# Joining small loads to large ones, taking the first group's values ahead of its queries, and scaling query rows in place of x, in an eight-core attention block

## The chip, the cores and the metric

The kernel runs on 8 cores of one Trainium2 chip. Each core handles one of the 8 batch elements and exchanges nothing with the others. The metric is device time in microseconds of the slowest core; lower is better.

## The reference, cut to what matters

```python
# per batch element: x (128, 512), ctx (128, 512), mask (128, 128); H = 32 heads of DH = 128
h = layernorm(x)                               # eps 1e-5, no weight
n = rmsnorm(h) * ln_weight                     # eps 1e-5
q, k, v = n @ w_q.T, ctx @ w_k.T, ctx @ w_v.T  # (128, 4096) each
score = q_h @ k_h.T + position_bias[h]         # masked with -inf, softmax, masked with 0
attn  = softmax(score) @ v_h                   # heads joined to (128, 4096)
x     = x + h + attn @ w_out.T
z     = layernorm(x)                           # top-1 router over 8 experts of rank 16
x     = x + lora(z)
```

All four weight matrices are float32, 8 MB each, and every core reads all of them.

## The kernel before

**Tiles and groups.** The 32 heads go in 8 groups (g) of 4, so a group has 512 columns of each of k, q, v and 512 rows of the output weight o. The contraction over 512 is cut in 4 blocks of 128. A unit is one weight load: in group 0, and for one late o group, one block of 128 x 512 (256 KB), else two blocks, 128 x 1024 (512 KB). There are 72 units. `step_order` (L50 to L70) writes out one list, STEPS, of units and of the steps between them, and each engine walks this one list with its own part of the work; the index of a unit in UNITS is its number m.

**Splitting.** To get float32 precision from matmuls in a reduced format, every weight unit is split in a high part (a cast, `round_unit`, on ACT L331 or POOL L290) and a low part (raw minus high, `low_unit`, on DVE L451 or POOL L281). `project` (L599) then makes three matmuls of 512 columns a block: L612, L613, L614. Raw units have 14 slots, the split ones 8. SP loads a unit when the low part of the unit 14 before it is done; a unit's high part waits for its load and, from unit 8 on, for PE to have used the unit 8 before it.

**Who splits what, and when.** `pool_rounds` (L90) gives POOL the high parts of all v and o units of blocks 2 and 3 from group 1 on, and those of FIRST_POOL_HIGHS; FIRST_POOL_LOWS names POOL's low parts. `ahead` (L106) turns HIGHS_AHEAD and LOWS_AHEAD into the units that an engine splits at the step of unit n: all up to reach(n) = n + a + 1, not included, where a is the largest lead of the pairs whose first number is at most n. At a step, ACT first rounds those units and then, if it is the last unit of k or q, copies the projected rows from PSUM (`move_rows`, L340); the values are copied at turn_q (`move_values`, L347).

**Group 0.** PE's list: k0, k1, turn_x, k2, k3, q0 to q3, turn_k, v0, v1, turn_q, v2, v3, scores. A turn is four 128 x 128 transposes on PE; ACT copies the result out of PSUM (`move_turned`, L354). Scores go to DVE (`shift_scores`, L462), ACT takes the exponential (`exps`, L359), DVE norms the probabilities (`norm_probs`, L468 to L472), and PE turns them and makes the heads (L708). `masked_bias` on POOL (L275) adds mask and bias first.

**x.** `norm_x` (L494) takes the statistics (L497, L498), lets ACT take the root (L392), does four short steps (L488 to L491), scales and shifts x to x_norm (L505), and PE turns that (L667). ACT and DVE split the turned x while multiplying ln_weight per partition (L386, L512).

**Loads.** All are issued by SP: ct_in (context, transposed), raw 0, ln_scale, x_in, raw 1 and so on; mask_in and the bias of group 0 go behind unit 7 (q3).

**Router.** At the end of group 6, POOL adds four blocks of the router's weights (L318 to L321) behind a high part that it rounds, and PE sums them over partitions (L677); PE's next work, group 7's k, stands behind this.

## Time and profile before

| | us |
|---|---|
| median of 3 runs | 146.03 |
| lowest and highest | 145.48, 146.54 |
| span of the profiled execution (core 5, the slowest) | 143.8 |
| spans of all cores in it | 142.2 to 143.8 |

The span runs from a core's first instruction to its last; the time of a run also holds what lies around that. No time of its own is given for the profiled execution. Times in the rows are counted from the start of the core's span. PE is TensorE (PEld its weight loads), DVE VectorE, ACT ScalarE, POOL GpSimd, SP the engine that issues loads.

### The profile page before, as it was taken

The page shows a single profiled execution, that of the slowest core. Times are in us where ns is not written, and L with a number is a line of the kernel's source. Part 1 is how long each engine was busy: PE and PEld are TensorE (multiplying, and loading weights), DVE is VectorE, ACT ScalarE, POOL GpSimd, SP SyncE. Part 2 cuts the span into 40 slices and gives each one's busy share as a digit, 9 for nine tenths or more (in the row PEclk, how much of TensorE's full clock was granted, in tenths as well). Part 3 has the DMA queues.
Part 4 walks back from the last instruction along what each step waited for, and adds up shares of the span by engine and source line. Part 5 has one row for each costly group of instructions (what it writes and reads, how often), then busy time and mean ns, then how long its engine had stood idle before and what let it go on. Part 6 is the DMA issues. An engine that isn't in the chain of part 4 may idle for free.

```text
span 143.8 us, 2146 instructions; the slowest of 8 cores (142.2 to 143.8 us)
## 1 busy us (share of the span) xinstructions
PE 129.2 (90%) x673; PEld 105.5 (73%) x673; DVE 121.1 (84%) x229; ACT 98.4 (68%) x192; POOL 48.0 (33%) x46
## 2 busy tenths in 40 slices
PE   5828998899899989989998999999999499999892
PEld 5616786678687868777886888888887388987870
DVE  0369587999979998999979997999999999397672
ACT  4355598897597776779695798679897266494340
POOL 3014607039016802340252059004405969200000
PEclk9975799999999999999999999999999999999999
DMA  4889999999999999999999999999999960000002
GB/s 140 151 301 312 321 319 306 359 333 337 316 343 320 273 302 328 318 346 336 350 351 329 354 328 326 302 291 308 341 323 313 300 254 19 0 0 5 0 0 73
DMA packets 12683, 37.13 MB, mean 258 GB/s; under 512 B 1664, under 2 KB 1920, under 8 KB 12672
## 3 DMA queue, kind: packets, MB, share of 16 engines
q1 hardware_dynamic: 12672, 37.00, 79.4%
q8 instruction: 5, 0.08, 0.3%
q14 instruction: 6, 0.05, 0.1%
HBM read 36.73 MB, written 0.26 MB: 257 GB/s over the span
## 4 chain that ended last, share of the span: by engine, by line
DVE 41%; PE 21%; DMA 16%; issue 8%; ACT 7%; POOL 5%; SPq 1%; DVEq 0%; POOLq 0%
DVE low L451 28%; DMA raw<-in_weights 12%; DMA x_in<-in_x 4%; ACT probs L359 4%; DVE probs L472 4%; PE project_bank L612 3%; PE project_bank L614 3%; PE project_bank L613 3%; ACT high L331 3%; POOL high L290 3%; DVE factor L468 2%; DVE heads_low L477 2%; PE heads_bank L708 1%; POOL router_part L319 1%; POOL router_part L318 1%
## 5 line engine op out<-in xcount | busy, mean ns | idle before, releaser
L451 DVE TENSOR_TENSOR low<-raw,high 128x1024 fp32r<-128x1024 f32 (+1 forms) x70 | 85.2, 1255 | 7.1 <-ACT high L331 6.1
L331 ACT CAST high<-raw 128x1024 fp32r<-128x1024 f32 (+1 forms) x54 | 50.2, 950 | 7.8 <-DMA raw<-in_weights 7.8
L290 POOL TENSOR_SCALAR high<-raw 128x1024 fp32r<-128x1024 f32 (+1 forms) x18 | 25.3, 1404 | 65.9 <-DMA raw<-in_weights 62.9
L612 PE MATMUL project_bank<-high,ct_high 128*128 128x512 f32 x64 | 27.8, 435 | 4.1 <-DVE low L451 4.0
L614 PE MATMUL project_bank<-high,ct_low 128*128 128x512 f32 x64 | 25.8, 403 | 0.0
L613 PE MATMUL project_bank<-low,ct_high 128*128 128x512 f32 x64 | 25.7, 402 | 0.0
L359 ACT ACTIVATE probs<-probs,neg_max 128x128 f32<-128x128 f32 x32 | 12.5, 391 | 9.6 <-DVE neg_max L462 9.6
L612 PEld LDWEIGHTS project_bank<-high,ct_high 128*128 128x128 f32 x64 | 12.5, 195 | 7.7 <-DVE low L451 5.8
L275 POOL TENSOR_TENSOR probs<-bias_in,mask_add 128x512 f32<-128x512 f32 x8 | 15.6, 1946 | 0.0
L614 PEld LDWEIGHTS project_bank<-high,ct_low 128*128 128x128 f32 x64 | 12.4, 195 | 2.9
L613 PEld LDWEIGHTS project_bank<-low,ct_high 128*128 128x128 f32 x64 | 12.5, 196 | 1.9
L612 PE MATMUL project_bank<-high,xt_high 128*128 128x512 f32 x32 | 12.8, 400 | 0.1
L614 PE MATMUL project_bank<-high,xt_low 128*128 128x512 f32 x32 | 12.5, 390 | 0.0
L613 PE MATMUL project_bank<-low,xt_high 128*128 128x512 f32 x32 | 12.5, 390 | 0.0
L624 PE MATMUL out_bank<-high,heads_high 128*128 128x512 f32 x28 | 12.2, 436 | 0.0
L625 PE MATMUL out_bank<-low,heads_high 128*128 128x512 f32 x28 | 11.0, 394 | 0.0
L628 PE MATMUL out_bank<-high,heads_low 128*128 128x512 f32 x28 | 9.5, 407 | 1.3 <-DVE heads_low L477 1.2
L685 PEld LDWEIGHTS score_bank<-k_t,q_t 128*128 128x128 f32 x64 | 8.3, 191 | 0.6
L708 PEld LDWEIGHTS heads_bank<-probs_t,values 128*128 128x128 f32 x64 | 8.3, 191 | 0.6
L685 PE MATMUL score_bank<-k_t,q_t 128*128 128x128 f32 x64 | 8.5, 275 | 0.0
L708 PE MATMUL heads_bank<-probs_t,values 128*128 128x128 f32 x64 | 8.4, 274 | 0.0
L374 ACT CAST heads_high<-heads_bank 128x512 fp32r<-128x512 f32 x8 | 4.7, 588 | 4.8 <-PE heads_bank L708 4.8
(113 smaller groups left out, 183.4 us busy)
## 6 DMA issues: line engine op xcount, KB each, us to landing
raw<-in_weights SPq DMA_DIRECT2D x56, 512.0 KB, 17.7
raw<-in_weights SPq DMA_DIRECT2D x16, 256.0 KB, 7.6
bias_in<-in_bias SPq DMA_DIRECT2D x8, 256.0 KB, 16.7
router_sb<-in_router SPq DMA_DIRECT2D x1, 272.0 KB, 15.7
ct_in<-in_ctx_t SPq DMA_DIRECT2D x1, 256.0 KB, 2.8
x_in<-in_x SPq DMA_DIRECT2D x1, 256.0 KB, 5.9
lora_sb<-in_lora_b SPq DMA_DIRECT2D x1, 256.0 KB, 19.7
out<-y SPq DMA_DIRECT2D x2, 128.0 KB, 1.8
```

The source lines that it names most:

```text
L275: nc.gpsimd.tensor_tensor(probs[:, g % 2], bias_in[:, g % 2], mask_add[:].unsqueeze(1).to_broadcast([P, GH, S]), ALU.add).then_inc(bias_ma ...
L290: nc.gpsimd.tensor_scalar(high[:, m % SPLIT_SLOTS, columns(m)], raw[:, m % RAW_SLOTS, columns(m)], 1.0, 0.0, ALU.mult, ALU.add).then_inc(p ...
L331: nc.scalar.copy(high[:, m % SPLIT_SLOTS, columns(m)], raw[:, m % RAW_SLOTS, columns(m)]).then_inc(act_high, 1)
L359: nc.scalar.activation(probs[:, g % 2, j, :], probs[:, g % 2, j, :], ACT.Exp, bias=neg_max[:, j:j + 1], scale=-1.0, accum_out=sums[:, j:j ...
L451: nc.vector.tensor_tensor(low[:, n, cols], raw[:, m % RAW_SLOTS, cols], high[:, n, cols].bitcast(F32), ALU.subtract).then_inc(dve_low, 1)
L612: nc.tensor.matmul(project_bank(w, g)[:], rows_high[:, c, :], w_high, start=(c == 0), stop=False)
L613: nc.tensor.matmul(project_bank(w, g)[:], rows_high[:, c, :], w_low, start=False, stop=False)
L614: last = nc.tensor.matmul(project_bank(w, g)[:], rows_low[:, c, :], w_high, start=False, stop=(c == C - 1))
L624: nc.tensor.matmul(out_bank[:], heads_high[:, g % 2, head(j)], w_high, start=(g == 0 and j == 0), stop=False)
L625: nc.tensor.matmul(out_bank[:], heads_high[:, g % 2, head(j)], w_low, start=False, stop=False)
L685: last = nc.tensor.matmul(score_place(j), q_t[:, head(j)], k_t[:, head(j)], start=True, stop=True)
L708: last = nc.tensor.matmul(heads_bank[:, head(j)], values[:, g % 2, head(j)], probs_t[:, head(j)], start=True, stop=True)
```

## The change

ln_weight rides behind the context in one load (2064 bytes a partition), issued by ACT instead of SP, and the mask rides behind x (2176 bytes a partition). In group 0 the order is k, v, q instead of k, q, v, with k's turn after v and q's turn after q, right ahead of the scores; the bias of group 0 is loaded behind q1. x is only centred before its turn; its row scale (one number per row) is worked out later and multiplied in when the query rows are copied out of PSUM, in every group. POOL takes other units of group 0, and the leads at the start are shorter. The rest of the list is as before.

```diff

@@ -37,7 +37,7 @@
...
-FIRST_UNITS = 2
+FIRST_UNITS = 1
...
@@ -54,7 +54,7 @@
...
     k, q, v = ([(w, 0, c, 1) for c in range(C)] for w in "kqv")
-    order = k[:2] + [("turn_x",)] + k[2:] + q + [("turn_k", 0)] + v[:2] + [("turn_q", 0)] + v[2:] + [("scores", 0)]
+    order = k[:2] + [("turn_x",)] + k[2:] + v + [("turn_k", 0)] + q + [("turn_q", 0), ("scores", 0)]
     for g in range(1, NG):
...
@@ -80,11 +80,11 @@
...
 POOL_HIGHS = {("v", 2), ("o", 2)}
-FIRST_POOL_HIGHS, FIRST_POOL_LOWS = {5, 9, 13}, {2, 6}
-HIGHS_AHEAD, LOWS_AHEAD = ((0, 3), (6, 4), (32, 5)), ((0, 2), (8, 3), (28, 4))
+FIRST_POOL_HIGHS, FIRST_POOL_LOWS = {9, 13}, {1, 3, 5, 7}
+HIGHS_AHEAD, LOWS_AHEAD = ((0, 2), (2, 3), (6, 4), (32, 5)), ((0, 1), (2, 2), (8, 3), (28, 4))
...
@@ -131,9 +131,9 @@
...
         high, low = sb("high", [P, SPLIT_SLOTS, UNIT], F32R), sb("low", [P, SPLIT_SLOTS, UNIT], F32R)
-        ct_in = sb("ct_in", [P, C, S])
+        ctx_ln_in = sb("ctx_ln_in", [P, C * S + C])
         ct_high, ct_low = sb("ct_high", [P, C, S], F32R), sb("ct_low", [P, C, S], F32R)
-        x_in, x_norm, base = sb("x_in", [P, D]), sb("x_norm", [P, D]), sb("base_rows", [P, D])
+        x_mask_in, x_centred, base = sb("x_mask_in", [P, D + S // 4]), sb("x_centred", [P, D]), sb("base_rows", [P, D])
         xt_high, xt_low = sb("xt_high", [P, C, S], F32R), sb("xt_low", [P, C, S], F32R)
...
@@ -226,6 +226,9 @@
...
+        ct_in, ln_scale = ctx_ln_in[:, 0:C * S], ctx_ln_in[:, C * S:]
+        x_in, mask_in = x_mask_in[:, 0:D], x_mask_in[:, D:].bitcast(U8)
         y_cols = [slice(i * D // 2, (i + 1) * D // 2) for i in range(2)]
...
@@ -244,14 +247,11 @@
...
-            sp.dma_start(ct_in[:], ctx_t).then_inc(ctx_loaded, 16)
             for m, unit in enumerate(UNITS):
...
                 if m == 0:
-                    sp.dma_start(ln_scale[:], ln_weight).then_inc(ln_scale_loaded, 16)
-                    sp.dma_start(x_in[:], x).then_inc(x_loaded, 16)
-                if unit == ("q", 0, 3, 1):
-                    sp.dma_start(mask_in[:], mask).then_inc(mask_loaded, 16)
+                    sp.dma_start(x_mask_in[:], x_mask).then_inc(x_loaded, 16)
+                if unit == ("q", 0, 1, 1):
                     load_bias(0)
...
@@ -306,7 +306,7 @@
...
                             low_unit(m)
-                if step == ("v", 0, 1, 1):
+                if step == ("q", 0, 1, 1):
                     pool.wait_ge(mask_ready, 1)
...
@@ -337,7 +337,13 @@
...
                     act.wait_ge(turned, 2 * g - 1 if w == "k" else 2 * g)
-                nc.scalar.copy(rows[:], project_bank(w, g)[:]).then_inc(moved, 1)
+                if w == "q":
+                    if g == 0:
+                        act.wait_ge(row_scale_ready, 1)
+                    nc.scalar.activation(rows[:], project_bank(w, g)[:], ACT.Identity, scale=small[:, 5:6]).then_inc(moved, 1)
+                else:
+                    nc.scalar.copy(rows[:], project_bank(w, g)[:]).then_inc(moved, 1)
...
@@ -374,12 +380,12 @@
...
+            act.dma_start(ctx_ln_in[:], ctx_ln).then_inc(ctx_loaded, 16)
             act.wait_ge(ident_ready, 1)
...
-                act.wait_ge(ln_scale_loaded, 16)
                 for c in range(C):
...
@@ -392,10 +398,9 @@
...
             act.wait_ge(ctx_loaded, 16)
-            nc.scalar.copy(ct_high[:], ct_in[:]).then_inc(ctx_high_ready, 1)
+            nc.scalar.copy(ct_high[:].rearrange("p c s -> p (c s)"), ct_in).then_inc(ctx_high_ready, 1)
             for m in range(FIRST_UNITS):
                 round_unit(m)
-            root(0)
             for step in STEPS:
...
@@ -403,17 +408,18 @@
...
                         move_rows(step[0], step[1])
-                    if step[:3] == ("v", NG - 1, 2):
-                        move_values(NG - 1)
+                    if step[0] == "v" and step[1] in (0, NG - 1) and UNIT_NO[step] == LAST_UNIT_NO[step[:2]]:
+                        move_values(step[1])
                 elif step[0] in ("turn_k", "turn_q"):
...
                         nc.scalar.activation(warm[:, 1:2], ident[:, 0:1], ACT.Exp)
-                    if step[0] == "turn_q" and step[1] < NG - 1:
+                    if step[0] == "turn_q" and 0 < step[1] < NG - 1:
                         move_values(step[1])
...
                     high_x()
+                    root(0)
                 elif step[0] == "scores":
...
@@ -490,19 +496,23 @@
...
-            def norm_x():
+            def centre_x():
...
                 dve.wait_ge(x_loaded, 16)
-                then(nc.vector.bn_stats(stats[:, 0, :], x_in[:]))
+                then(nc.vector.bn_stats(stats[:, 0, :], x_in))
                 then(nc.vector.bn_aggr(mean_var[:], stats[:, 0, :]))
+                nc.vector.tensor_scalar(x_centred[:], x_in, mean, None, ALU.subtract).then_inc(x_centred_ready, 1)
                 then(nc.vector.tensor_scalar(v, var, EPS, None, ALU.add))
                 nc.vector.scalar_tensor_tensor(v_both, v, EPS, var, ALU.mult, ALU.add).then_inc(square_ready, 1)
-                low_unit(1)
+            def scale_x():
                 dve.wait_ge(root_ready, 1)
-                for ins in inverse_root(both, root_both, v_both, spare_both):
-                    then(ins)
-                nc.vector.tensor_scalar(x_norm[:], x_in[:], mean, both, ALU.subtract, ALU.mult).then_inc(x_normed, 1)
+                then(nc.vector.reciprocal(both, root_both))
+                then(nc.vector.scalar_tensor_tensor(spare_both, both, v_both, both, ALU.mult, ALU.mult))
+                then(nc.vector.tensor_scalar(spare_both, spare_both, -0.5, 1.5, ALU.mult, ALU.add))
+                nc.vector.tensor_tensor(both, both, spare_both, ALU.mult).then_inc(row_scale_ready, 1)
...
@@ -521,27 +531,28 @@
...
                 then(nc.vector.scalar_tensor_tensor(base_shift, mean, -1.0, one, ALU.mult, ALU.mult))
-                then(nc.vector.tensor_scalar(base[:], x_in[:], one, base_shift, ALU.mult, ALU.add))
+                then(nc.vector.tensor_scalar(base[:], x_in, one, base_shift, ALU.mult, ALU.add))
             def make_mask():
-                dve.wait_ge(mask_loaded, 16)
-                nc.vector.tensor_scalar(mask_add[:], mask_in[:], 1.0, MASKED, ALU.subtract, ALU.mult).then_inc(mask_ready, 1)
+                nc.vector.tensor_scalar(mask_add[:], mask_in, 1.0, MASKED, ALU.subtract, ALU.mult).then_inc(mask_ready, 1)
             dve.wait_ge(ctx_high_ready, 1)
-            nc.vector.tensor_tensor(ct_low[:], ct_in[:], ct_high[:].bitcast(F32), ALU.subtract).then_inc(ctx_low_ready, 1)
+            nc.vector.tensor_tensor(ct_low[:].rearrange("p c s -> p (c s)"), ct_in, ct_high[:].rearrange("p c s -> p (c s)").bitcast(F32),
+                                    ALU.subtract).then_inc(ctx_low_ready, 1)
             low_unit(0)
-            norm_x()
+            centre_x()
             for step in STEPS:
...
                             low_unit(m)
-                    if step == ("k", 0, 2, 1):
-                        low_x()
-                    if step == ("q", 0, 3, 1):
+                    if step == ("v", 0, 0, 1):
+                        scale_x()
                         make_mask()
...
                         residual()
+                elif step[0] == "turn_x":
+                    low_x()
                 elif step[0] == "scores":
...
@@ -662,9 +673,9 @@
...
             def turn_x():
-                pe.wait_ge(x_normed, 1)
+                pe.wait_ge(x_centred_ready, 1)
                 for c in range(C):
-                    last = nc.tensor.transpose(turned_x(c), x_norm[:, head(c)], ident[:])
+                    last = nc.tensor.transpose(turned_x(c), x_centred[:, head(c)], ident[:])
                     if c % 2:
...
@@ -776,20 +787,20 @@
...
     x, context, mask = np.asarray(x), np.asarray(ctx_4096), np.asarray(mask_BxSxS2_bk0)
+    ln_weight = np.asarray(L0_xattn_ln_weight).reshape(C, P).T
     shared = {
...
         "bias": np.asarray(L0_xattn_position_bias).reshape(NG, GH, S, S).transpose(0, 2, 1, 3),
-        "ln_weight": np.asarray(L0_xattn_ln_weight).reshape(C, P).T,
         "router": np.concatenate([np.asarray(L0_ffn_A).reshape(E * R, C, P), np.asarray(L0_ffn_route_w).reshape(E, C, P)]).transpose(2, 1, 0),
...
     by_core = [
-        {"x": np.ascontiguousarray(x[b]), "ctx_t": np.ascontiguousarray(context[b].reshape(S, C, P).transpose(2, 1, 0)),
-         "mask": np.ascontiguousarray(mask[b]), **shared}
+        {"x_mask": np.concatenate([x[b], np.ascontiguousarray(mask[b]).view(np.float32)], axis=1),
+         "ctx_ln": np.concatenate([context[b].reshape(S, C, P).transpose(2, 1, 0).reshape(P, C * S), ln_weight], axis=1), **shared}
         for b in range(B)
     ]
-    names = ("x", "ctx_t", "weights", "mask", "bias", "ln_weight", "router", "lora_b")
+    names = ("x_mask", "ctx_ln", "weights", "bias", "router", "lora_b")
     nc = bacc.Bacc("TRN2", target_bir_lowering=False, num_devices=B)
...
```

## Rows read from the trace of the kernel before

**Rows 1.** Page: busy us, share, instructions; then DMA in tenths, 40 slices

```profile
PE 129.2 (90%) x673; PEld 105.5 (73%) x673; DVE 121.1 (84%) x229; ACT 98.4 (68%) x192; POOL 48.0 (33%) x46
...
DMA  4889999999999999999999999999999960000002
```

**Rows 2.** Timeline, PE: start, us, line, tiles; heads(0), heads(3), heads(5)

```profile
32.89 1.05 PE L708 MATMUL heads_bank<-probs_t,values 128*128 128x128 f32 x8
...
79.48 1.05 PE L708 MATMUL heads_bank<-probs_t,values 128*128 128x128 f32 x8
...
107.65 1.05 PE L708 MATMUL heads_bank<-probs_t,values 128*128 128x128 f32 x8
```

**Rows 3.** Windows: stretch, busy us of each engine, granted clock, DMA share, GB/s

```profile
30.00:76.00 46.00, 43.90 (x229) 35.59 (x228) 43.33 (x68) 35.35 (x65) 17.20 (x11) 1.00 1.00 327
76.00:106.00 30.00, 29.35 (x161) 24.78 (x160) 28.56 (x47) 23.77 (x44) 9.20 (x6) 1.00 0.99 322
```

**Rows 4.** Timeline ahead of the router's sum; brackets: idle before, what ended it

```profile
109.67 2.07 POOL L290 TENSOR_SCALAR high<-raw 128x1024 fp32r<-128x1024 f32 x1 [7.34 <-DMA raw<-in_weights]
...
112.05 1.05 PE L685 MATMUL score_bank<-k_t,q_t 128*128 128x128 f32 x8
...
115.15 0.50 PE L677 MATMUL heads_bank<-router_part,ones 128*128 128x136 f32 x2 [2.04 <-POOL router_part L321]
```

**Rows 5.** Core 4: span and clock; timeline, heads(0), heads(3), router's sum

```profile
core 4: 142.4 us, clock 0.960
...
33.97 1.05 PE L708 MATMUL heads_bank<-probs_t,values 128*128 128x128 f32 x8
...
79.99 1.05 PE L708 MATMUL heads_bank<-probs_t,values 128*128 128x128 f32 x8
...
113.68 0.50 PE L677 MATMUL heads_bank<-router_part,ones 128*128 128x136 f32 x2
```

**Rows 6.** Windows of core 5 at the start, columns as in rows 3

```profile
3.50:5.50 2.00, 2.00 (x11) 1.86 (x9) 1.02 (x2) 1.24 (x2) 0.00 (x0) 1.00 0.70 46
8.00:20.00 12.00, 9.52 (x33) 7.18 (x34) 10.03 (x23) 8.08 (x18) 4.82 (x4) 0.72 0.96 314
10.00:15.00 5.00, 4.52 (x12) 3.32 (x13) 4.86 (x13) 2.90 (x8) 2.73 (x3) 0.50 0.95 303
```

**Rows 7.** DMA view of core 4: packets started in 4 to 5, in 5 to 5.5

```profile
DMA packets 10, 0.02 MB, mean 20 GB/s; under 512 B 0, under 2 KB 0, under 8 KB 10
...
DMA packets 120, 0.08 MB, mean 166 GB/s; under 512 B 80, under 2 KB 80, under 8 KB 120
```

**Rows 8.** Timeline of core 5, 5 to 13 us

```profile
5.17 0.69 DVE L451 TENSOR_TENSOR low<-raw,high 128x512 fp32r<-128x512 f32 x1 [0.29 <-ACT high L331]
...
8.07 0.69 DVE L497 BATCH_NORM_STATS2 stats<-x_in 128x6 f32<-128x512 f32 x1 [2.20 <-DMA x_in<-in_x]
...
10.05 0.80 PE L612 MATMUL project_bank<-high,ct_high 128*128 128x512 f32 x1 [3.17 <-DVE low L451]
...
10.19 1.29 POOL L281 TENSOR_TENSOR low<-raw,high 128x512 fp32r<-128x512 f32 x1 [8.30 <-ACT high L331]
...
11.53 0.55 DVE L505 TENSOR_SCALAR x_norm<-x_in,mean_var,small 128x512 f32<-128x512 f32 x1
...
12.13 0.69 PE L667 MATMUL turn_bank<-ident,x_norm 128*128 128x128 f32 x2 [0.43 <-DVE x_norm L505]
```

**Rows 9.** Timeline of core 5, ACT from 18 us; then DVE

```profile
18.85 0.59 ACT L340 COPY q_rows<-project_bank 128x512 f32<-128x512 f32 x1
...
25.38 1.06 ACT L331 CAST high<-raw 128x1024 fp32r<-128x1024 f32 x1 [0.73 <-DMA raw<-in_weights]
...
26.47 0.28 DVE L462 CUSTOM_DVE_ANT_0 probs<-score_bank,probs 128x128 f32<-128x128 f32 x1
```

**Rows 10.** Chain that ended last, in order of time: one of q1's matmuls

```profile
16.59 0.23 PE project_bank L612
```

More of the change, by code:

```diff
@@ L118, in lows_at, with build @@
     return ahead(n, LOWS_AHEAD)
-def build(nc, x, ctx_t, weights, mask, bias, ln_weight, router, lora_b, out):
+def build(nc, x_mask, ctx_ln, weights, bias, router, lora_b, out):
     with ExitStack() as ctx:
@@ L143, in build @@
         bias_in = sb("bias_in", [P, 2, GH, S])
-        mask_in, mask_add = sb("mask_in", [P, S], U8), sb("mask_add", [P, S])
+        mask_add = sb("mask_add", [P, S])
         ident = sb("ident", [P, P])
-        ln_scale = sb("ln_scale", [P, C])
         router_sb, lora_sb = sb("router_sb", [P, C, E * R + E]), sb("lora_sb", [E * R, D])
@@ L167, in build @@
         bias_loaded = [sem(f"bias_loaded{i}") for i in range(2)]
-        ctx_loaded, x_loaded, ln_scale_loaded, mask_loaded = sem("ctx_loaded"), sem("x_loaded"), sem("ln_scale_loaded"), sem("mask_loaded")
+        ctx_loaded, x_loaded = sem("ctx_loaded"), sem("x_loaded")
         router_loaded, lora_loaded = sem("router_loaded"), sem("lora_loaded")
@@ L174, in build @@
         dve_low, pool_low = sem("dve_low"), sem("pool_low")
+        row_scale_ready = sem("row_scale_ready")
         square_ready, root_ready = sem("square_ready"), sem("root_ready")
-        x_normed, x_turned, xt_high_ready, xt_low_ready = sem("x_normed"), sem("x_turned"), sem("xt_high_ready"), sem("xt_low_ready")
+        x_centred_ready, x_turned, xt_high_ready, xt_low_ready = sem("x_centred_ready"), sem("x_turned"), sem("xt_high_ready"), sem("xt_low_ready")
         ones_ready, router_part_ready = sem("ones_ready"), sem("router_part_ready")
```

## The prediction

> **What bounds the kernel now.** Read the page first, for busy shares and tenths. [rows 1] PE is busy 90% and DVE 84% of the 143.8 us, and the DMA row reads 8 or 9 from the third slice to about 115 us. Three resources run nearly full at once, so the question is which of them binds where.
>
> Then the marks of PE's progress in the timeline. The first matmul of heads(g) comes once a group [rows 2]: heads(0) at 32.89, heads(3) at 79.48, heads(5) at 107.65. The first three groups take 15.53 us each, the last two 14.08. In those two PE is busy 29.35 of 30 us [rows 3]; 14.08 us is PE's own pace, and the first three groups carry 3 x 1.45 = 4.35 us of waiting on PE. The window of 30 to 76 shows only 2.10 us of PE idle; a matmul's end is modelled, so short waits vanish in it, and I go by the marks. From 30 to 76 us DVE is busy 43.33 of 46 us [rows 3]: 2.67 us idle. From heads(5) to the end of scores(6) PE takes 5.45 us (107.65 to 113.10), and it starts the router's sum at 115.15, after 2.04 us of waiting for POOL [rows 4], whose chain starts at a DMA landing (its cast at 109.67 sat idle for 7.34 us before it) and takes 5.4 us. The tail from there is 28.7 us and untouched by the change: 115.15 + 28.68 = 143.83. Core 4 has the same tail from 113.68 without the wait, to 142.4 [rows 5].
>
> So the early part hands gains and losses on only through three gates: DMA landings, slack (4.35 us on PE, 2.67 on DVE), and the router's sum. Core 4 shows how well slack takes up a delay: its heads(0) starts at 33.97, 1.08 behind core 5, its heads(3) at 79.99, 0.51 behind [rows 5], and it ends 1.4 us before core 5.
>
> **The start, by windows and the DMA view.** The stream of core 5 moves 46 GB/s from 3.5 to 5.5 us, against 314 from 8 to 20 [rows 6]. The hole costs 2.0 x (1 - 46/314) = 1.7 us; with its edges I take 1.9. On core 5 the 16-byte packets of ln_scale follow raw 0 just then, which makes them the first suspect. But core 4 moves 20 GB/s from 4 to 5 us and starts 10 packets there, none under 512 bytes; its small ones come after 5.0 us [rows 7]. There the hole is in the middle of a weight load. I read it as something that all cores meet at that time, and that stays when ln_scale goes.
>
> **The change part by part.**
>
> *Loads joined.* ln_scale (2 KB) and mask_in (16 KB) lose their own transfers; their bytes are 0.06 us of a stream at 314 GB/s [rows 6], and SP saves two issues. Bounds: 0 if the hole stays, 1.9 us earlier landings if ln_scale's packets made it. I take 0, the nearer to core 4's row. ct_in goes out by ACT's queue beside raw 0, so both may land when raw 0 does, and ct_high and high 0 then stand in one row on ACT; a first matmul up to 1.0 us later is hidden, as PE waits 3.17 us for unit 1 after it [rows 8]. The Trainium skill ("DMA: Bandwidth & Descriptors", "Queues, rings and completion order") says that a DMA engine takes turns between queues packet by packet, which would be this sharing; no row of before shows two load queues.
>
> *x only centred.* x is there at 8.07, and its turn starts at 12.13 [rows 8]. Now come the statistics of 0.69, some 0.4 for the aggregate with its gaps, and a subtraction of 0.55 (the length of the x_norm it replaces): 9.7. The root and the four short DVE steps move behind v0's lows; they fit between group 0's lows (below), 0 on the chain, 1.6 us if they did not. PE however has k1 ahead of the turn, and k1's low is POOL's now: 1.29 us where DVE took 0.69. k1 started at 10.05 and starts at 10.65, ends at 12.3, and the turn runs 12.3 to 13.4: 0.2 later. While landings stay, the early x buys nothing. DVE sheds two lows (POOL does four where it did two), 1.4 us. The row scale turns q_rows' COPY of 0.59 us [rows 9] into an ACTIVATE: between 0 and that length again, each group; PE runs two other turns and a v half between the copy and its reader, so I take 0.
>
> *Values before queries.* PE, a unit being three matmuls 0.23 us apart [rows 10], or 0.43 at the slow clock: k2, k3 to 15.8; v0 from 16.05 (its low comes after low_x); v1 17.3; v2 17.95; v3 18.95 to 19.65 (its low is POOL's, 17.5 to 18.9); k's turn to 20.3; q0 to q3 behind DVE's lows of units 8 to 11, to 22.9. scale_x sits ahead of low 8 on DVE and is in these numbers.
>
> *The wait this brings.* ACT's list is static: at unit n's step it first rounds the units that HIGHS_AHEAD names, then moves rows. q3 was unit 7 and had only unit 11 ahead of its copy, so q_rows was copied at 18.85 [rows 9]. q3 is unit 11 now, reach(11) is 16, and ACT rounds unit 15 first, which isn't in POOL's sets. ACT starts unit 15's cast at 25.38, straight from its landing, after 0.73 us of idling for it [rows 9]. So q_rows is copied from 26.46 to 27.05, though PE has the queries at 22.9. Behind it wait PE's turn_q; ACT's q_t and then its table load, beside the scores; PE's scores, with all units of group 1 queued behind them, since v2 and v3, which stood between turn_q and the scores, are gone from there; and DVE's shift of the scores.
> PE is idle from 22.9 to 27.1. In before, a hole of 3.17 us up to 10.05 is followed by a granted clock of 0.50, the 1.2 GHz level, over 10 to 15 us [rows 6, 8]. I count the slow rate until some 32 us: turn_q 1.1 (as x's turn, 12.13 to 13.24) to 28.2; q_t 0.6 to 28.85; scores 2.1 (1.05 at full rate [rows 4]) to 31.0; k's first half 1.75 to 32.75; three more halves of 6 x 0.23 = 1.37 to 36.85; two turns 0.9 to 37.75; v's first half to 39.1; heads(0) at 39.25, 6.35 us late. If the clock had not fallen it would be 37.1, if it stayed down longer 40.5. DVE starts to shift the scores at 30.0 and ends at 31.5, where it started at 26.47 [rows 9] and took 0.9: 4.1 late.
>
> *What is left at the end.* PE at its own pace: 39.25 + 5 x 14.08 + 5.45 = 115.1 at the router's sum. POOL's chain is tied to a landing and stays ready at 115.1. So core 5 goes on at 115.15 as before; core 4, which went on at 113.68, moves to about 115, an end at 143.8. DVE agrees: 4.1 less the 2.67 it can recover is 1.4 late at 76 us, inside PE's 2.0. The 6.35 us are eaten by 4.35 of slack and the 2.04 of the router's wait. Not all slack can be used (core 4 gave back half of its 1.08), so I add 0.4: span 144.2. For the profiled execution only its span, 143.8, is shown; the median of the runs is 146.03, which is 2.2 more, and I keep that difference: **146.4 us**.
>
> **Rivals.**
> *The hole goes with ln_scale (faster).* For it: on core 5 the small packets and the hole coincide. Against: core 4 [rows 7]. Everything tied to a landing comes 1.9 earlier: unit 15 at 23.5, heads(0) at 37.35, PE at the router's sum at 113.2, POOL ready at 113.2, span 113.2 + 28.7 = 141.9; with 0.2 of unusable slack 142.1, that is **144.3 us**. The Trainium skill ("DMA: Bandwidth & Descriptors", "Specifications") asks for at least 512 bytes a transfer and says that below it the engine reads, modifies and writes; by that rule ln_scale's 16-byte rows are the dear ones, and this rival is what would follow.
> *DVE cannot recover (slower).* From 30 to 76 us DVE is 94% busy [rows 3]. If its idle time there is latency between DVE and ACT and no slack, the late shift of the scores, 4.1 us, reaches the router: scores(6) end at 113.10 + 4.1 = 117.2 where PE went on at 115.15, + 2.05, **148.1 us**. It decides as soon as heads(3) is more than 4 us late. Against: core 4's rows.
> *The wait for unit 15 does not come*, and nothing else changes: 146.0, inside the forecast's range.
>
> **Chances.** Forecast 0.42 (the last case with it), the hole goes 0.34, DVE cannot recover 0.24. The unknown terms reach from -1.9 (landings) to +2.05 (slack), with some 0.2 around them: 143.9 to 148.2; the forecast's own range is 145.6 to 147.3. A measurement of this kernel tells about 1%, 1.46 us, from no change. 144.3 is just beyond that, so a part of the first rival is "same": faster 0.30, same 0.44, slower 0.26.
>
> **What would show it.** Right: a hole between 3.5 and 5.5 us still; x's turn at 12 to 13 us; q_rows behind unit 15's cast, at 26 to 27; PE idle over 3 us between q3 and turn_q; heads(0) near 39, heads(3) near 81.5; little or no wait ahead of the router's sum. Wrong: no hole, unit 1 landed before 7 us (first rival); heads(3) past 83 (second); q_rows copied by 23.5 (my reading of ACT's list).

## The result, and the profile after

The changed kernel takes 153.96 us (median, 153.10 to 155.07) against 145.75 (145.26 to 146.54) for the kernel before beside it: ratio 1.057 [1.0514, 1.0627]. The forecast was 146.4, in a range of 145.6 to 147.3, and with every unknown term against it 148.2; it was wrong. Some executions of any of these programs are longer by more than 1.5%, often at a lower granted clock on some cores: ratios leave them out, and a core of a profile that ran at a clock below 0.86 is not read.

The view of all cores shows that none of them escaped (142.2 to 143.8 us before):

```profile
core 2: 151.2 us, clock 0.932
core 3: 151.3 us, clock 0.962
...
core 5: 147.3 us, clock 0.986
```

Timeline of the slowest core, 3, ScalarE and then TensorE, to be set against [rows 9]:

```profile
23.35 1.05 ACT L331 CAST high<-raw 128x1024 fp32r<-128x1024 f32 x1 [1.74 <-DMA raw<-in_weights]
24.95 1.05 ACT L331 CAST high<-raw 128x1024 fp32r<-128x1024 f32 x1 [0.56 <-DMA raw<-in_weights]
25.91 0.68 ACT L344 ACTIVATE q_rows<-project_bank,small 128x512 f32<-128x512 f32 x1
...
26.64 0.66 PE L672 MATMUL turn_bank<-ident,q_rows 128*128 128x128 f32 x4 [3.65 <-ACT q_rows L344]
27.98 2.07 PE L696 MATMUL score_bank<-k_t,q_t 128*128 128x128 f32 x8 [0.68 <-ACT q_t L360]
...
39.61 1.05 PE L719 MATMUL heads_bank<-probs_t,values 128*128 128x128 f32 x8
```

Two roundings straight from their landings stand ahead of the query rows (18.85 on core 5 before, 25.91 on core 3 now). TensorE idles 3.65 us for them, the scores run at half rate (2.07 us for 1.05), and heads(0) starts at 39.61. The forecast said 39.25, for these same reasons.

The same core 75 us later, TensorE and then VectorE:

```profile
113.09 1.05 PE L719 MATMUL heads_bank<-probs_t,values 128*128 128x128 f32 x8
...
119.60 1.22 PE L639 MATMUL out_bank<-high,heads_low 128*128 128x512 f32 x2 [2.70 <-DVE heads_low L483]
120.62 1.91 PE L696 MATMUL score_bank<-k_t,q_t 128*128 128x128 f32 x8
122.32 0.62 PE L688 MATMUL heads_bank<-router_part,ones 128*128 128x136 f32 x2
...
113.74 0.15 DVE L494 RECIPROCAL small<-small 128x1 f32<-128x1 f32 x1
...
115.20 0.55 DVE L534 TENSOR_SCALAR base_rows<-x_mask_in,small 128x512 f32<-128x512 f32 x1
115.78 3.17 DVE L457 TENSOR_TENSOR low<-raw,high 128x1024 fp32r<-128x1024 f32 x2
118.87 0.68 DVE L483 TENSOR_TENSOR heads_low<-heads_bank,heads_high 128x512 fp32r<-128x512 f32 x1
```

heads_low of group 5 is the low part of that group's heads, which the output projection on TensorE needs. In VectorE's list, whose order is fixed, it stands behind residual() (113.74 to 115.75) and the low parts of units 59 and 60 (3.17 us). TensorE waits 2.70 us (2.70 or 2.71 on all eight cores), its clock falls again, and the router's sum comes at 122.32, with no wait for GpSimd any more (2.04 us in [rows 4]). The windows of core 3, columns as in [rows 3], show that second fall, which came on cores 2, 3 and 4 (0.69, 0.84, 0.69); on the other five the granted clock stayed at 1.00 over this stretch after the same wait:

```profile
76.00:115.00 39.00, 38.96 (x204) 31.98 (x203) 35.94 (x62) 31.35 (x61) 14.88 (x11) 1.00 0.99 322
115.00:126.00 11.00, 8.30 (x37) 6.85 (x36) 10.65 (x22) 4.79 (x14) 1.30 (x3) 0.84 0.16 65
```

Start times by the same rows of every core give the account, mean of the eight cores in us:

| | before | after | later by |
|---|---|---|---|
| heads(0) | 33.14 | 38.59 | 5.45 |
| heads(3) | 79.47 | 82.84 | 3.37 |
| heads(5) | 107.77 | 111.85 | 4.08 |
| router's sum | 114.06 | 120.30 | 6.24 |
| span | 142.8 | 149.5 | 6.7 |

2.1 us are absorbed in three groups, 0.7 are lost again in two, and 2.2 more between heads(5) and the router's sum. That last stretch took 8.0 us where the clock held and 9.2 where it fell, and the tail behind it 30.3 us on cores 2 and 4 where it took 28.7 to 29.0 on the others. The marks of further runs below are read the same way.

The wait itself is not new. In the kernel before, cores 2, 3 and 6 already stood 1.26, 1.26 and 1.32 us for heads_low of group 5, behind the same residual(); this is core 2:

```profile
112.58 0.73 PE L628 MATMUL out_bank<-high,heads_low 128*128 128x512 f32 x2 [1.26 <-DVE heads_low L477]
```

The forecast was worked out on cores 5 and 4, where it did not show.

### The profile page after: what moved, and what is told of

The parts are those of the page before. It is cut to its first block, busy times and chain, and to the rows that moved or that the text cites. A ratio compares the mean times of both kernels' runs of the same rounds, so it can differ in the third digit from the quotient of the medians.

```text
span 151.3 us, 2143 instructions; the slowest of 8 cores (147.3 to 151.3 us)
## 1 busy us (share of the span) xinstructions
PE 133.8 (88%) x673; PEld 108.7 (72%) x673; DVE 122.7 (81%) x227; ACT 99.2 (66%) x193; POOL 43.8 (29%) x47
## 3 DMA queue, kind: packets, MB, share of 16 engines
q1 hardware_dynamic: 12240, 36.74, 74.6%
## 4 chain that ended last, share of the span: by engine, by line
PE 53%; DVE 20%; DMA 9%; SPq 7%; ACT 5%; issue 3%; DVEq 0%
DVE low L457 15%; DMA raw<-in_weights 9%; PE project_bank L623 8%; PE project_bank L624 8%; PE project_bank L625 8%; SPq L241 6%; PE score_bank L696 5%; PE out_bank L639 4%; PE heads_bank L719 4%; PE turn_bank L672 3%; PE out_bank L636 3%; PE out_bank L635 3%; PE probs_bank L706 2%; ACT probs L365 2%; ACT high L331 2%
## 5 line engine op out<-in xcount | busy, mean ns | idle before, releaser
L457 DVE TENSOR_TENSOR low<-raw,high 128x1024 fp32r<-128x1024 f32 (+1 forms) x68 | 88.4, 1340 | 5.8 <-ACT high L331 4.8
L290 POOL TENSOR_SCALAR high<-raw 128x1024 fp32r<-128x1024 f32 (+1 forms) x17 | 23.1, 1357 | 76.1 <-PE project_bank L625 46.2
L623 PE MATMUL project_bank<-high,ct_high 128*128 128x512 f32 x64 | 28.9, 451 | 4.6 <-DVE low L457 4.1
L625 PE MATMUL project_bank<-high,ct_low 128*128 128x512 f32 x64 | 26.5, 414 | 0.0
L624 PE MATMUL project_bank<-low,ct_high 128*128 128x512 f32 x64 | 26.4, 413 | 0.0
L275 POOL TENSOR_TENSOR probs<-bias_in,mask_add 128x512 f32<-128x512 f32 x8 | 12.2, 1523 | 0.0
L696 PEld LDWEIGHTS score_bank<-k_t,q_t 128*128 128x128 f32 x64 | 9.9, 226 | 1.5 <-ACT q_t L360 0.9
L696 PE MATMUL score_bank<-k_t,q_t 128*128 128x128 f32 x64 | 10.3, 314 | 0.7 <-ACT q_t L360 0.7
L344 ACT ACTIVATE q_rows<-project_bank,small 128x512 f32<-128x512 f32 x8 | 5.5, 689 | 7.8 <-PE project_bank L625 7.8
L281 POOL TENSOR_TENSOR low<-raw,high 128x512 fp32r<-128x512 f32 x4 | 5.4, 1352 | 11.2 <-ACT high L331 11.2
```

Of the source, the lines that this page charges most:

```text
L290: nc.gpsimd.tensor_scalar(high[:, m % SPLIT_SLOTS, columns(m)], raw[:, m % RAW_SLOTS, columns(m)], 1.0, 0.0, ALU.mult, ALU.add).then_inc(p ...
L457: nc.vector.tensor_tensor(low[:, n, cols], raw[:, m % RAW_SLOTS, cols], high[:, n, cols].bitcast(F32), ALU.subtract).then_inc(dve_low, 1)
L623: nc.tensor.matmul(project_bank(w, g)[:], rows_high[:, c, :], w_high, start=(c == 0), stop=False)
L624: nc.tensor.matmul(project_bank(w, g)[:], rows_high[:, c, :], w_low, start=False, stop=False)
L625: last = nc.tensor.matmul(project_bank(w, g)[:], rows_low[:, c, :], w_high, start=False, stop=(c == C - 1))
L696: last = nc.tensor.matmul(score_place(j), q_t[:, head(j)], k_t[:, head(j)], start=True, stop=True)
```

## Experiments

**Which part of the change costs.** First the order alone, with the few steps that must go with it:

```diff
-    order = k[:2] + [("turn_x",)] + k[2:] + q + [("turn_k", 0)] + v[:2] + [("turn_q", 0)] + v[2:] + [("scores", 0)]
+    order = k[:2] + [("turn_x",)] + k[2:] + v + [("turn_k", 0)] + q + [("turn_q", 0), ("scores", 0)]
...
-                    if step[:3] == ("v", NG - 1, 2):
-                        move_values(NG - 1)
+                    if step[0] == "v" and step[1] in (0, NG - 1) and UNIT_NO[step] == LAST_UNIT_NO[step[:2]]:
+                        move_values(step[1])
...
```

> The kernel before with the order of the change alone: the first group's values ahead of its queries, with the copy of the values and the mask and bias steps moved as the change moves them; loads, the full normalization of x, the first roundings and the place of the tiles as before. Theory (the order is the part that costs: it is what puts the copy of the query rows behind the roundings of units 14 and 15 in ScalarE's list): turn of the queries over at 26 to 28 us, heads(0) at 38.5 to 41, the router's sum at 118 to 122, time 151 to 155. Rival (the change's first roundings or its row scale on the query rows are needed for the loss): turn of the queries by 24 and a time of at most 148.

Ratio 1.0578 [1.0495, 1.0661]: the order alone brings the whole loss. Its marks (heads(0), heads(3), heads(5), router's sum) are 38.39, 82.70, 111.55, 119.73, as in the changed kernel. Then the opposite, the changed kernel with ScalarE's list turned so that the query rows come first:

```diff
...
+                    late = step in (("q", 0, 2, 1), ("q", 0, 3, 1))
+                    if not late:
...
                         move_rows(step[0], step[1])
+                        if late:
+                            round_unit(14)
...
                         nc.scalar.activation(warm[:, 1:2], ident[:, 0:1], ACT.Exp)
+                        round_unit(15)
```

> The changed kernel, but in group 0 ACT copies the query rows before it rounds units 14 and 15 (14 after the copy, 15 after the turned queries and the table load). Theory 1 (the early wait starts the loss, and the late stall and the fallen clock follow from it): PE idles under 1 us between q3 and turn_q, no slow clock near 25 to 32 us, heads(0) near 35 us instead of 39.6, the 2.7 us stall at o of group 5 shrinks and the clock doesn't fall at 117; time 147 to 149 us. Theory 2 (PE's slower pace and the start are what costs, the wait would be absorbed): heads(0) comes earlier, yet the time stays above 151.

Ratio 1.0017 [0.9971, 1.0063]. heads(0) at 34.35 in the mean, the router's sum at 114.11; the time is even below the 147 to 149 that was expected. With two of ScalarE's instructions moved, the rest of the change costs and gains nothing. The joined loads alone, on the kernel before:

```diff
-            sp.dma_start(ct_in[:], ctx_t).then_inc(ctx_loaded, 16)
+            sp.dma_start(ctx_ln_in[:], ctx_ln).then_inc(ctx_loaded, 16)
...
-                    sp.dma_start(ln_scale[:], ln_weight).then_inc(ln_scale_loaded, 16)
-                    sp.dma_start(x_in[:], x).then_inc(x_loaded, 16)
+                    sp.dma_start(x_mask_in[:], x_mask).then_inc(x_loaded, 16)
...
-                    sp.dma_start(mask_in[:], mask).then_inc(mask_loaded, 16)
```

> The kernel before with the loads joined and nothing else: ln_weight rides with the context, the mask with x, all on SP's queue in the old places. Theory 1 (the hole at 3.5 to 5.5 us isn't from the small load; the joint tile only shifts the tiles behind it by 16 bytes): first units land within 0.5 us of before, matmul spacing 232 ns, time +1 to +2 us (147 to 148). Rival (the hole goes with the 16-byte packets): unit 1 lands by 7 us instead of 8 to 9, time 144.5 or less.

Ratio 1.0024 [0.9972, 1.0075]: the 1 to 2 us more that were expected did not come, nor did the rival's gain. Its windows of core 5, to be set against [rows 6]:

```profile
3.50:5.50 2.00, 2.00 (x11) 1.87 (x9) 0.69 (x1) 0.62 (x1) 0.00 (x0) 1.00 0.77 63
```

The stream still moves only 63 GB/s there, with one packet under 512 bytes in that stretch where the kernel before had 144; over the eight cores it is 63 to 151 GB/s, and was 31 to 168. So ln_scale did not make the hole. The Trainium skill ("DMA: Bandwidth & Descriptors", "Specifications") asks for at least 512 bytes a transfer for line rate and says that below it the engine reads, modifies and writes. Here taking such transfers away is worth nothing that can be measured (1.0024).

**How a late start becomes a late end.** A wait alone, in the kernel before, for the landing of unit 15 and of unit 14:

```diff
+                if w == "q" and g == 0:
+                    pe.wait_ge(slot_loaded[1], 32)
```

That is unit 15; for unit 14 it is `slot_loaded[0]`.

> The kernel before with one wait added: TensorE does not turn the first group's queries before the weights of unit 15 have landed (in the kernel before that landing is at 24.7 to 25.4 us, its turn of the queries at 20). The order of the projections, the loads and ScalarE's list stay as before. Theory (the loss of the change is a late start of the first group's queries and what that sets off, and nothing else of the change is needed): heads(0) ends at 37.5 to 40 instead of 32.9, the groups run at about 14.5 us instead of 14.1, the router's sum comes at 118 to 122 and the time is 151 to 155. Rival (a late start alone is absorbed by the slack that the groups and the router's wait have, and the loss of the change needs its other parts, the joined loads or the order): heads(0) late too, but the router's sum by 116.5 and the time at most 148.5.

> The same wait, but for unit 14 (landing about 22.7 us in the kernel before): a smaller dose, about 2.5 us of delay. Theory that there is a point beyond which a delay is no longer absorbed: heads(0) at 35 to 36, the router's sum at most 1 us later than before, time 145.5 to 147.5. Rival, that every microsecond of delay at the start is paid at the end: time 148 to 150.

Unit 15: marks 39.00, 82.91, 111.80, 119.89, those of the changed kernel again, and times of 151.07 to 153.49, as expected. The ratio is 1.0306 [1.0168, 1.0444], from two executions beside a kernel before that was itself slower on this chip; it lies below the 1.057 of the changed kernel. So the late queries alone bring all of the loss by the marks, and more than half by the ratio. Unit 14: no time is known for it. All six executions took 156.85 to 158.59 us, because in each of them two to six cores ran at a granted clock of 0.81 to 0.85, while none of the 13 of the kernel before beside them did; whether the wait brings that on is not shown. In the profile these are cores 2 and 3 (0.81 from 30 us to the end). The other six have heads(0) at 34.69 to 36.04, the router's sum at 114.5 to 115.5 and spans of 143.2 to 144.2: on them the delay is absorbed. A dose between, the query rows ahead of unit 15 but behind unit 14:

```diff
...
+                    late = step == ("q", 0, 3, 1)
+                    if not late:
...
                         move_rows(step[0], step[1])
+                        if late:
+                            round_unit(15)
```

> The changed kernel with the copy of the first query rows ahead of the rounding of unit 15 alone, still behind that of unit 14: a dose between the changed kernel (turn of the queries at 26.4 to 28.2) and the one with the rows ahead of both (22.8 to 27.0). Theory of a threshold (a first group's heads by about 37 us is absorbed, by 39 it is not): turn of the queries at 25 to 26, heads(0) at 37 to 38.5, cores on both sides of the threshold, time 146 to 151. Rival (in proportion: each microsecond late at the start costs the same at the end): 150 to 152 with all cores alike.

1.0396 [1.0366, 1.0425], 151.3 us, at the upper end of what was expected, and cores on both sides: 142.2 and 142.3 us (heads(0) at 34.87, 34.73) against 147.2 to 149.4 (36.74 to 38.05), and one at 144.7 (37.34). The loss does not grow in proportion to the delay, it jumps. The run with the order alone shows what jumps. Core 4 (142.5 us) and core 3 (148.1 us) are only 0.68 us apart at heads(0), 35.73 and 36.41. VectorE of core 4, then of core 3, from the end of residual():

```profile
107.83 0.55 DVE L524 TENSOR_SCALAR base_rows<-x_in,small 128x512 f32<-128x512 f32 x1
108.41 3.21 DVE L451 TENSOR_TENSOR low<-raw,high 128x1024 fp32r<-128x1024 f32 x2
111.55 0.68 DVE L477 TENSOR_TENSOR heads_low<-heads_bank,heads_high 128x512 fp32r<-128x512 f32 x1
...
112.04 0.55 DVE L524 TENSOR_SCALAR base_rows<-x_in,small 128x512 f32<-128x512 f32 x1
112.62 3.14 DVE L451 TENSOR_TENSOR low<-raw,high 128x1024 fp32r<-128x1024 f32 x2
115.69 0.68 DVE L477 TENSOR_TENSOR heads_low<-heads_bank,heads_high 128x512 fp32r<-128x512 f32 x1
```

At heads(5) TensorE is 1.57 us apart (108.35, 109.92), VectorE 4.2. ScalarE, one softmax earlier, again core 4 and core 3:

```profile
99.49 0.40 ACT L359 ACTIVATE probs<-probs,neg_max 128x128 f32<-128x128 f32 x1 [0.29 <-DVE neg_max L462]
...
101.05 1.99 ACT L331 CAST high<-raw 128x1024 fp32r<-128x1024 f32 x2
...
102.68 0.40 ACT L359 ACTIVATE probs<-probs,neg_max 128x128 f32<-128x128 f32 x1 [2.27 <-DVE neg_max L462]
...
104.24 1.98 ACT L331 CAST high<-raw 128x1024 fp32r<-128x1024 f32 x2
```

On the late core ScalarE idles 2.27 us for VectorE's shift of the scores, and its next rounding, at which VectorE's next low part waits, comes 3.19 us later. VectorE holds up ScalarE, and ScalarE's roundings hold up VectorE: both fall back against TensorE, until heads_low(5) is missing. Where this reaches TensorE is seen one step on, at the turn of the probabilities, on core 4 (heads(4) at 94.27) and core 3 (heads(4) at 95.47):

```profile
105.87 0.39 PE L614 MATMUL project_bank<-high,xt_low 128*128 128x512 f32 x1
106.10 0.60 PE L695 MATMUL probs_bank<-ident,probs 128*128 128x128 f32 x4
...
107.08 0.39 PE L614 MATMUL project_bank<-high,xt_low 128*128 128x512 f32 x1
107.59 0.42 PEld L695 LDWEIGHTS probs_bank<-ident,probs 128*128 128x128 f32 x4 [0.55 <-DVE probs L472]
107.60 0.66 PE L695 MATMUL probs_bank<-ident,probs 128*128 128x128 f32 x4
```

Up to this turn all matmuls of the group keep the same distance from heads(4) on both cores, within 0.02 us. The late core then turns the probabilities 0.30 us later, the next turn adds 0.05, and heads(5) comes 14.45 us after heads(4) instead of 14.08.

So a group has two paces, and the last one tells the cores apart. Take the profiles of the twelve kernels here that leave VectorE's list from group 1 on as it was, 94 cores. From heads(4) to heads(5), 59 of them take 14.07 to 14.31 us, wait at most 1.93 us for heads_low(5) and end by 146.7; the other 35 take 14.43 to 14.49, wait 2.58 to 2.72 and end from 146.2 on. The slow pace is found on 1 of 54 cores with heads(0) before 36.2, on 8 of 12 between 36.2 and 38, and on 26 of 28 above 38. A late start makes it likely and does not decide it: in the run called best below, core 1 has heads(0) at 33.21 and the slow pace, and two cores of the wait for unit 15 (38.98, 38.92) were back at 14.09 in the last group, waited 1.08 and 1.91 us and ended at 146.2 and 146.7.

**VectorE's list ahead of heads_low(5).** Four edits of the changed kernel take something out of it: residual() in group 2; residual() behind the last turn of the queries; the low part of unit 60 behind heads_low(5); low parts three units ahead instead of four.

```diff
@@ residual early
-                    if step == ("q", ROUTER_GROUP, 0, 2):
+                    if step == ("q", 2, 0, 2):
                         residual()
@@ residual late
-                    if step == ("q", ROUTER_GROUP, 0, 2):
-                        residual()
...
+                elif step == ("turn_q", NG - 1):
+                    residual()
@@ unit 60 behind
-                        if m in DVE_LOW_NO and m >= FIRST_UNITS:
+                        if m in DVE_LOW_NO and m >= FIRST_UNITS and m != 60:
...
                     low_heads(step[1])
+                    if step[1] == NG - 3:
+                        low_unit(60)
@@ three ahead
-HIGHS_AHEAD, LOWS_AHEAD = ((0, 2), (2, 3), (6, 4), (32, 5)), ((0, 1), (2, 2), (8, 3), (28, 4))
+HIGHS_AHEAD, LOWS_AHEAD = ((0, 2), (2, 3), (6, 4), (32, 5)), ((0, 1), (2, 2), (8, 3))
```

> The changed kernel with VectorE's residual work (the 2 us block that stands ahead of the last group's heads' low part) done in group 2 instead of beside the router's group. Theory (part of the loss is the 2.7 us in which TensorE waits at the output projection of group 5 for VectorE, and the clock that falls behind that wait): the wait shrinks to under 1 us, there is no second stretch at 1.2 GHz, and the time falls by 2 to 6 us, to 148 to 152. Rival (VectorE is simply late by what the groups lost, and the block only moves with it): the wait stays over 2 us and the time stays at 153 to 155.

> The changed kernel with the residual block moved behind the last group's turn of the queries, where VectorE of the kernel before idles for 2.3 us. Theory: heads_low of group 5 comes 2.1 us earlier, the step goes from 4.6 to at most 2.6 us, TensorE's clock does not fall behind it, and the time falls by 3 to 6 us, to 148 to 151; what is left over the kernel before is the groups' 14.5 us. Rival (VectorE is late by the groups' loss and the block only exposes it earlier or later): at most 1.5 us come back.

> The changed kernel with VectorE's remainder of unit 60 behind heads_low of group 5 instead of ahead of it. Theory (the wait of TensorE at the output projection of group 5 is VectorE's list: 2.1 us of residual and two remainders ahead of heads_low): the wait shrinks by one remainder, 1.2 to 1.6 us, from 4.6 to 5.1 us of step length to 3.2 to 3.8, and the time by as much, to 151 to 153. Rival (heads_low waits for its own input from ScalarE): the step stays at 4.6 or more and the time at 153.5 to 154.5.

> The changed kernel with VectorE's remainders three units ahead of TensorE to the end, instead of four from unit 28 on, so that one remainder less stands ahead of every shift of scores and of heads_low. Theory (the queue ahead of the shift makes the softmax late, and with it the turn of the probabilities and ScalarE's next rounding): the wait at the turn of the probabilities (0.2 us a group) goes, heads(3) to heads(5) takes 28.2 to 28.6 us instead of 29.0, the step at the output projection of group 5 shrinks to 3.5 us or less, time 150 to 152.5. Rival (three units are too few, TensorE waits for remainders instead): the groups stay at 14.5 us or grow, time 153 or more.

| run | ratio | heads(5) to router's sum | span, mean |
|---|---|---|---|
| changed kernel | 1.057 | 8.45 | 149.5 |
| residual early | 1.0262 [1.0181, 1.0344] | 5.70 | 147.9 |
| residual late | 1.0327 [1.0220, 1.0434] | 5.58 | 148.2 |
| unit 60 behind | 1.0319 [1.0238, 1.0401] | 6.41 | 148.2 |
| three ahead | 1.0291 [1.0232, 1.0350] | 5.10 | 148.8 |

Each of them gives back 2.0 to 3.4 us of the stretch and 2.4 to 3.1 of the 5.7 per cent (across chips; the changed kernel ran beside none of them). The wait for heads_low(5) fell to 0.4 us at most with either residual edit, and to 1.6 with unit 60 behind. The late residual gives back less than its stretch, because the block now makes the last softmax late, where TensorE waits anew (core 6):

```profile
134.49 0.66 PE L706 MATMUL probs_bank<-ident,probs 128*128 128x128 f32 x4 [0.99 <-DVE probs L478]
```

The run with three units ahead does not answer what it was made for: its groups took 15.2 us, but the granted clock was 0.91 in that stretch, on a chip where the kernel before took 147.89. Neither theory's number can be read from it; only that TensorE no longer waits at the output projection. What is left in all four, some 3%, stands in the marks ahead of this stretch: heads(5) comes at 112.4 to 115.0 in the mean, and at 107.8 in the kernel before.

**The place of the tiles.** The changed tiles shift those behind them by 16 bytes (and more). An unused 16-byte tile in the kernel before (shift16), and ctx_ln_in widened in the changed one (aligned), which puts the tiles behind it on multiples of 512 bytes up to x_mask_in:

```diff
@@ shift16
-        ct_in = sb("ct_in", [P, C, S])
+        ct_in, gap = sb("ct_in", [P, C, S]), sb("gap", [P, 4])
@@ aligned
-        ctx_ln_in = sb("ctx_ln_in", [P, C * S + C])
+        ctx_ln_in = sb("ctx_ln_in", [P, C * S + S])
...
```

> The kernel before with nothing but an unused tile of 16 bytes a partition put between the context tile and its high part. Theory 1: matmul spacing goes from 227 to about 232 ns for all matmuls whose weights are the shifted context and x tiles, a group on PE from 14.08 to 14.3 us, time +1 to +2 us. Theory 2 (placement does not matter): nothing changes, 145.5 to 146.5 us.

> The changed kernel, with only the joint context tile made wider (from 516 to 640 floats a partition, the load unchanged), so that the tiles behind it start on multiples of 512 bytes again. Theory 1 (PE's pace fell because the tiles of turned context and x sit 16 bytes off): matmul spacing in the middle returns from 232 to 237 ns to 227 ns, a group from 14.5 to 14.2 us, and the time falls by 1 to 2 us to about 152.5. Theory 2 (the pace has another cause, such as contention or the clock): spacing stays at 232 and more, time unchanged.

1.0008 [0.9967, 1.0048] and 1.0476 [1.0337, 1.0614]. Matmuls of core 5, before and then with the gap:

```profile
86.56 0.39 PE L612 MATMUL project_bank<-high,ct_high 128*128 128x512 f32 x1
...
88.59 0.39 PE L612 MATMUL project_bank<-high,xt_high 128*128 128x512 f32 x1
...
86.53 0.40 PE L612 MATMUL project_bank<-high,ct_high 128*128 128x512 f32 x1
...
88.62 0.40 PE L612 MATMUL project_bank<-high,xt_high 128*128 128x512 f32 x1
```

Nine matmuls in 2.03 us, and in 2.09: 226 and 232 ns apart. Aligned brought the distance only to 231 or 232 ns in the mean of each core, not to the 227 that was expected; with x_mask_in widened too (full, below) it is 227 to 228. The effect is real, and hidden: the 1 to 2 us that were expected from shift16 did not come, and the groups that a late start makes take 14.5 us with either spacing (heads(3) to heads(5) 29.0 us in the changed kernel, 28.9 with the order alone and the old places), so TensorE's own rate is not what sets them.

**Is there a version that beats both?** The order with the query rows first and all tiles in their old places (full); that with the context's load on SP (best); that with the late residual too (first and late), measured twice; and on the kernel before the residual block in group 4, and late.

> The changed kernel with ScalarE copying the first group's query rows ahead of the rounding of units 14 and 15, and with the two joined tiles widened so that every tile behind them begins where it did in the kernel before. Theory (the order of ScalarE's list is the whole loss, and the place of the tiles costs 5 to 10 ns a matmul that slack mostly absorbs): matmuls are again about 227 ns apart, a group takes 14.1 us, and the time is 145 to 146, equal to the kernel before within 1%. Rival (the joined loads or the order cost something by themselves that the earlier run without the widening hid): 147.5 or more.

> The changed kernel with the query rows ahead of the roundings of units 14 and 15, the tiles in their old places, and the context's load back in front of SP's queue. If the load on ScalarE's own queue made the start later (context landed at 4.9 to 7.4 us against 3.5 to 4.6), the heads of group 0 come at 33.5 to 35.5 on all cores and the time is 0.993 to 1.000 of the kernel before. If the start is set by the bytes that arrive whatever queue asks for them: heads(0) spread from 34 to 38 by core as in the earlier run, ratio 1.000 to 1.005.

> The changed kernel with the query rows first in ScalarE's list, the tiles in their old places, the context's load on SP and the residual block late: no core should fall over the edge at the output projection of group 5 (in the run without the late residual two cores had 3.8 and 4.6 us there and spans of 145.0 and 146.2, the others 141.6 to 143.0). Theory: spans of 141.5 to 144 and a time 0.985 to 0.998 of the kernel before. Rival (the edge has another cause than the residual block): ratio 1.000 to 1.006 as in that run.

> The kernel with the query rows first, the tiles in their old places, the context's load on SP and the residual block late, measured in five rounds. Expected: ratio 0.985 to 0.997 of the kernel before. If the earlier 0.989 came from a slow sample of the kernel before, it is 0.998 to 1.003.

> The kernel before with VectorE's residual block moved from group 6 to group 4. If the wait of TensorE at the output projection of group 5 (0.1 to 2.4 us by core in the kernel before) sets the router's sum, it comes 0.5 to 1.5 us earlier and the time falls to 0.990 to 0.997 of before. Rival: the router's wait for GpSimd's part takes the place of that wait and the ratio is 1.00 within 0.4%.

> The kernel before with the residual block in the same late place. If the wait for GpSimd's router part (2.04 us on its slowest core) is what sets the router's sum, nothing moves: ratio 0.998 to 1.002. If the residual block and its remainders set it on the slowest cores: 0.990 to 0.997.

Ratios in this order: 1.0010 [0.9942, 1.0078], 1.0049 [1.0012, 1.0085], 0.989 [0.979, 0.999], 1.0007 [0.9964, 1.0049], 1.0008 [0.9944, 1.0072], 0.9942 [0.9885, 0.9999]. The 0.989 did not come back with three times the executions, on another chip. The last, the late residual on the kernel before, has an interval that ends just under 1 and was measured once, so it stays open; none of the others is faster. The load on SP brought heads(0) to 33.2 to 35.3 us, from 33.2 to 37.9 in full, and no gain in time.

## Why the prediction was wrong, point by point

- *Loads joined*, 0: right (1.0024), and the rival "the hole goes" fell with it. In the changed kernel, where its load starts beside raw 0, the context is cast at 5.24 on core 5 instead of 3.53; hidden, as said.
- *x only centred*: its turn starts at 12.53 on core 3, forecast 12.3. *Row scale*: 0.69 us for 0.59, covered.
- *Values before queries*: q3 ends at 22.99, forecast 22.9.
- *The wait this brings*: q_rows at 25.91 (26.46), turn_q after 3.65 us of idling, heads(0) 39.61 (39.25), on the other cores 37.54 to 39.19. Right, and shown to be what starts the loss: the order alone has all of it (1.0578), the rows first have none (1.0017), and a bare wait gives the same marks.
- *What is left at the end*: **this step failed.** It said that 4.35 us of slack and the 2.04 us of the router's wait eat the delay, at TensorE's own pace. Core 3 against that working: heads(0) 0.36 later; three groups in 44.46 us instead of 42.24, 2.22; two in 29.02 instead of 28.16, 0.86; heads(5) to the router's sum 9.23 instead of 5.45, 3.78. The sum is 7.22, and 115.1 + 7.22 is the measured 122.32. Each assumed that TensorE alone sets the pace once it is late. The groups run at 14.5 instead of 14.08 (of 4.35 us, 2.0 came back), and the stretch behind heads(5), taken from cores on which VectorE was early enough, holds a wait of its own as soon as VectorE is not: 2.70 us, and 1.25 more where the clock fell behind it. Rows of the kernel before had that wait on three cores.
- *Rival "DVE cannot recover"*: the right resource at the wrong place. Its test, heads(3) past 83, came true on 3 of the 8 cores; but it priced the late shift at 2.05 us and named neither heads_low(5) nor the roundings that VectorE and ScalarE wait for in turn. Core 4 of [rows 5] was read as proof that lateness is absorbed; it was 1.08 us late, and most cores fall into the slow pace only from 3 to 4 us on.

What stays open: the late group's extra 0.37 us is shown to arise at the turn of the probabilities, and the rows show VectorE and ScalarE waiting for each other; that this loop is what makes the probabilities late by the same amount group after group is argued, not shown. Nor is it shown why one core with heads(0) at 37.34 came through and one with 36.41 did not, or why the clock fell on three of eight cores after the same wait.

## What to carry to other kernels

When a step moves in one engine's order, write out what the other engines' static lists now put ahead of its consumers; a copy that waits behind work tied to a later landing costs that landing. Before a delay is called absorbed, take each engine's slack separately, and ask of every instruction ahead of the next handover whether that engine is still early: slack read off one engine is an upper bound, and lateness well past what the trace has ever shown is outside it. Read the handover on every core: three of eight already showed the wait that the forecast left out. Vary the delay itself: bare waits of two sizes and a dose between showed, core by core, that the loss jumps.

## What the hardware showed that was not expected

Moving the tiles behind it by 16 bytes made the fp32r matmuls of 512 columns start 232 instead of 226 ns apart, at a granted clock of 1.00 in both. After 2.70 us of waiting the granted clock of core 3 was 0.84 over 115 to 126 us, in a stretch where it had been 1.00 before: on three cores of eight a late wait was paid for twice, 9.2 us from heads(5) to the router's sum for 8.0. And the 46 GB/s hole at 3.5 to 5.5 us is not made by small packets: it was 63 GB/s with one of them for 144, while in the changed kernel, with the context on ScalarE's queue, it lies earlier:

```profile
1.50:3.50 2.00, 1.83 (x9) 1.83 (x10) 0.00 (x0) 1.16 (x2) 0.39 (x9) 1.00 0.68 145
3.50:5.50 2.00, 2.00 (x11) 1.87 (x9) 0.00 (x0) 0.26 (x1) 0.00 (x0) 1.00 0.98 356
```

(core 5; before 240 and 46 GB/s.)
